# Order within a step of the first attention: column sum, transpose copy and normalisation moved

**Trace summary.** The page is one execution under the profiler, slowest core; times in us unless marked ns, Lnnn a source line. Parts: engine busy times, 40 slices in busy tenths (PEclk is TensorE's granted clock), DMA queues, the critical chain, the costliest instruction groups (busy, mean ns, idle before and its releaser), DMA issues.

```text
span 440.8 us, 7232 instructions
## 1 busy us (share of the span) xinstructions
PE 382.7 (87%) x2467; PEld 271.5 (62%) x2467; DVE 330.3 (75%) x585; ACT 264.8 (60%) x601; POOL 222.7 (51%) x222
## 2 busy tenths in 40 slices
PE   1898997588888998878689989999999999999996
PEld 1686786587777788766356655455545555555542
DVE  5876438877888887788677655888888888888832
ACT  2365375577877777876345764565555555555572
POOL 4629413643444444343320044766776677667751
PEclk9898898799999999999999876999999999999998
DMA  4000720710000000000000000000000000000000
GB/s 133 0 1 0 95 60 0 103 52 26 22 26 24 25 23 25 26 1 1 0 1 0 0 2 0 2 5 6 4 2 4 7 6 0 7 4 6 2 5 10
DMA packets 3156, 7.95 MB, mean 18 GB/s; under 512 B 752, under 2 KB 1136, under 8 KB 2960
## 3 DMA queue, kind: packets, MB, share of 16 engines
q1 hardware_dynamic: 3120, 7.49, 7.8%
HBM read 1.47 MB, written 0.59 MB: 5 GB/s over the span
## 4 chain that ended last, share of the span: by engine, by line
PE 63%; DVE 20%; issue 8%; ACT 4%; POOL 2%; DMA 1%; SPq 0%; DVEq 0%; POOLq 0%; ACTq 0%
PE ps L709 11%; PE ps L652 10%; PE ps L551 8%; PE ps L692 7%; PE ps L589 7%; DVE yb L1107 4%; PE ps L440 3%; PE ps L576 3%; DVE es L1195 3%; DVE small L1174 3%; PE ps L563 2%; PE ps L461 2%; PE ps L679 2%; PE ps L670 2%; PE ps L613 2%
## 5 line engine op out<-in xcount | busy, mean ns | idle before, releaser
L1174 DVE TENSOR_REDUCE small<-ps 128x1 f32<-128x512 f32 (+1 forms) x180 | 109.6, 633 | 34.3 <-PE ps L652 33.7
L932 ACT ACTIVATE ex<-ps 128x384 f32<-128x384 f32 x216 | 91.4, 495 | 61.3 <-PE ps L692 61.0
L421 POOL TENSOR_TENSOR es<-ex 128x384 f32<-128x384 f32 x58 | 60.3, 1039 | 81.3 <-PE ps L711 49.1
L402 POOL TENSOR_TENSOR rsum<-rsum,prob 128x576 f32<-128x576 f32 x36 | 48.7, 1353 | 66.5 <-DVE rsum L1128 66.5
L652 PE MATMUL ps<-kst,qst 96*128 96x512 f32 (+1 forms) x180 | 75.5, 443 | 1.7 <-DVE small L1174 1.3
L709 PE MATMUL ps<-ex,vst 128*32 128x384 f32 x432 | 62.9, 512 | 7.7 <-DVE es L1195 7.4
L424 POOL TENSOR_TENSOR es<-es,ex 128x384 f32<-128x384 f32 x58 | 60.1, 1037 | 4.6
L711 PE MATMUL ps<-es,wts 128*32 128x384 f32 x144 | 62.0, 513 | 0.0
L652 PEld LDWEIGHTS ps<-kst,qst 96*128 96x128 f32 x180 | 33.5, 196 | 44.8 <-DVE small L1174 30.3
L589 PE MATMUL ps<-wts,rsum 128*120 128x128 f32 x252 | 36.3, 285 | 20.4 <-DVE yb L1107 15.7
L692 PE MATMUL ps<-qst,kst 98*128 98x384 f32 x216 | 52.3, 351 | 1.8 <-ACT qst L921 1.8
(11 more groups left out here) (147 smaller groups left out, 597.1 us busy)
## 6 DMA issues: line engine op xcount, KB each, us to landing
prob<-prob SPq DMA_DIRECT2D x12, 252.0 KB, 2.8
mrest<-mst SPq DMA_DIRECT2D x6, 144.0 KB, 5.8
wts<-in_w SPq DMA_DIRECT2D x1, 857.5 KB, 6.3
mst<-mst SPq DMA_DIRECT2D x4, 192.0 KB, 4.6
x<-in_x SPq DMA_DIRECT2D x2, 288.0 KB, 4.5
out<-res SPq DMA_DIRECT2D x12, 48.0 KB, 1.5
wh<-wl SPq DMA_DIRECT2D x4, 108.0 KB, 3.9
wrst<-wl SPq DMA_DIRECT2D x6, 36.0 KB, 2.2
```

Of the source, the lines that this page charges most:

```text
L402: nc.gpsimd.tensor_tensor(row_sums(r), row_sums(r), down, ALU.add).then_inc(S["row_sum"], 1)
L421: own(nc.gpsimd.tensor_tensor(v, ex[:, k % EX], ex[:, (k + 1) % EX], ALU.add))
L932: A(ex[:, k % EX], ps[:, 3 + k % 4, 0:CH], ACT.Exp).then_inc(S["s_exp"], 1)
L1174: V.reduce_max(mx[:, n % 2, t, u:u + 1], ps[:, k % 2, 0:MAXU[u][1]], AX.X).then_inc(S["a_max"], 1)
```

**Timings so far.**

| what | value |
|---|---|
| time, median of 3 runs | 443.13 us (436.55 to 443.43) |
| the profiled execution's own time | 442.62 us |
| its span | 440.8 us |
| busy share PE / DVE / ACT / POOL | 87% / 75% / 60% / 51% |
| granted TensorE clock, mean | 0.953 |
| scores of the first attention, first and last | 47.6 to 186.4 us |
| transposes, first and last | 77.0 to 210.6 us |
| maxima (L1086): idle before them, released by the scores | 33.7 us |

**Computes.**

```python
embed_w = prelu(conv1x1(x, Wa, ba), aa)
match_in = prelu(conv1x1(x, W1, b1), a1)
raw_w = extract_patches(embed_w, 6, 2)          # values: one 6x6 patch for each of 576 keys
ref = prelu(conv1x1(mean2x2(x), W2, b2), a2)
w = extract_patches(ref, 3, 1)
wn = w / maximum(sqrt(sum(w * w)), 1e-4)        # keys
xp = extract_patches(match_in, 3, 1)            # queries
yi = softmax(10 * wn @ xp.T, axis=keys)         # 576 x 2304 for each image
yt = conv_transpose(yi, raw_w, stride=2)
yd = conv(yt, Wd, stride=2) + bd
x = x + yd / 6                                  # on the group-normalised x, then the second block:
x = x + softmax(q.T @ k) v                      # ordinary attention over 2304 positions
```

**Patch.** In VectorE's step the first column sum comes ahead of the maximum and the second stays where both stood. In ScalarE's step the transpose copy and the (now absent) normalisation come ahead of the exponential. The lags of transposes, column sums, products and final rows are one step shorter; the placing of the product stands last in ScalarE's step and takes tile s - 7 in step s, where TensorE multiplies that tile in its step s + 1. POOL normalises every tile.

```diff
-SUM_LAG, TR_LAG, COL_LAG, PV_LAG, FINAL_LAG = 5, 7, 8, 9, 10
+SUM_LAG, TR_LAG, COL_LAG, PV_LAG, FINAL_LAG = 5, 6, 7, 8, 9
...
             for step in range(NT + PV_LAG):
+                r = step - TR_LAG
+                if 0 <= r < NT:
+
+                    t, c = r % QT // HL, SUM_ORDER[r % HL]
+                    act.wait_ge(S["tr_mm"], r + 1)
+                    if r == 0:
+                        act.wait_ge(S["w_ready"], B)
+                        act.wait_ge(S["rows_in0"], ROWS_IN)
+                        act.wait_ge(S["m_ready"], 3 * B)
+                    if r >= QT:
+                        act.wait_ge(S["col_sum"], min(r - QT + HL + 1, QT))
+                    nc.scalar.copy(yt[:, :, c, :, WL * t:WL * t + WL],
...
                 if step < NT:
...
                       accum_out=zsum[:, step % QT:step % QT + 1]).then_inc(S["exp_done"], 1)
-                n = step - 1
-                if 0 <= n < NT and norm_on_act(n):
...
-                r = step - PV_LAG
+                r = step + 1 - PV_LAG
...
-                r = step - TR_LAG
-                if 0 <= r < NT:
...
+            def first_column_sum(r):
+
+                t, c = r % QT // HL, SUM_ORDER[r % HL]
+                w0, w1 = columns(t)
+                n = WL - 1 if t == 0 else WL
+                dve.wait_ge(S["tr_copied"], r + 1)
+                if r >= 2:
+                    dve.wait_ge(S["pv_mm"], r - 1)
+                right = ps[0:KT, 4:6].rearrange("p k f -> p (k f)")[:, 0:7 * P] \
+                    .rearrange("p (k h w) -> p k h w", h=HH, w=WL)[:, 2:7, :, WL - n:WL]
+                V.tensor_tensor(yb[:, r % 2, :, :, 0:n], right, yt[:, 1:6, c, :, w0:w0 + n], ALU.add)\
+                    .then_inc(S["col_part"], 1)
+
+            def second_column_sum(r):
...
+                dve.wait_ge(S["col_part"], r + 1)
+                k = 0 if t else 1
+                V.tensor_tensor(o[:, :, :, k:n], o[:, :, :, k:n], yt[:, 0:5, c, :, w0 + k - 1:w0 + n - 1], ALU.add)\
+                    .then_inc(S["col_sum"], 1)
+
             for step in range(NT + FINAL_LAG + 1):
+                r = step - COL_LAG
+                if 0 <= r < NT:
+                    first_column_sum(r)
                 if step < NT:
                     dve.wait_ge(S["scores"], step + 1)
...
-                r = step - COL_LAG
                 if 0 <= r < NT:
...
+                    second_column_sum(r)
...
 def norm_on_act(step):
 
-    return step % 2 == 1
+    return False
```

More of the change, by code:

```diff
@@ L835, in _ @@
             for step in range(NT + PV_LAG):
+                r = step - TR_LAG
[9 more added lines that the diff above has]
+                    nc.scalar.copy(yt[:, :, c, :, WL * t:WL * t + WL],
+                                   ps[0:KT, 4:6].rearrange("p k f -> p (k f)")[:, 0:7 * P]
+                                   .rearrange("p (k h w) -> p k h w", h=HH, w=WL)).then_inc(S["tr_copied"], 1)
+                n = step - 1
+                if 0 <= n < NT and norm_on_act(n):
+                    gi, hl = n // HL, TILE_ORDER[n % HL]
+                    act.wait_ge(S["rz_ready"], n + 1)
+                    v = prob[:, gi % 2, hl + 1, 1:HS + 1]
+                    A(v, v, ACT.Copy, scale=rz[:, n % QT:n % QT + 1]).then_inc(S["norm_act"], 1)
                 if step < NT:
@@ L1081, in add_up @@
                 own.wait()
+            def first_column_sum(r):
[10 more added lines that the diff above has]
+            def second_column_sum(r):
+                t, c = r % QT // HL, SUM_ORDER[r % HL]
+                w0, w1 = columns(t)
+                n = WL - 1 if t == 0 else WL
+                o = yb[:, r % 2]
+                if t == TW - 1:
+                    own(V.tensor_tensor(o[:, :, :, n:n + 1], yt[:, 1:6, c, :, w1 - 1:w1], yt[:, 0:5, c, :, w1 - 2:w1 - 1],
+                                        ALU.add))
+                dve.wait_ge(S["col_part"], r + 1)
+                k = 0 if t else 1
+                V.tensor_tensor(o[:, :, :, k:n], o[:, :, :, k:n], yt[:, 0:5, c, :, w0 + k - 1:w0 + n - 1], ALU.add)\
+                    .then_inc(S["col_sum"], 1)
             for step in range(NT + FINAL_LAG + 1):
+                r = step - COL_LAG
+                if 0 <= r < NT:
+                    first_column_sum(r)
                 if step < NT:
```

**Effect.** Change in run time: -1.0%.

The time fell from 441.54 to 434.88 us (medians of 13 runs each, 436.12 to 443.8 and 431.92 to 437.84). The ratio is 0.9895, with a 95% interval of 0.986 to 0.993; it leaves out runs over 1.5% above the fastest of their kernel, which are six of the kernel before and none of the changed one, and so it is nearer to 1 than the quotient of the medians, 0.985. The forecast was 430 us, from 423 to 438, and 13 us less than before. The time lies in that range and the direction held; the size did not, as the gain is 6.7 us by the medians and 4.6 us by the ratio.

A forecast was written before the change was run, and what follows sets the result against it. It took a TensorE wait loop, no engine full, to bound the first attention: 12 us from the steady steps, about 2.9 from the drain, against 1 to 2 at the start; 13 us less in all, 430 us, from 423 to 438.

The forecast's parts named there:

- This part of the forecast: Steady first attention: TensorE idles 0.62 us of a 3.80 us step until the first column sum frees banks; the change breaks that loop.
- 0.45 less than now; over 27 steps 12 us: Steady first attention: a new loop of 6.7 us over two steps, 3.35 us a step, saving 12 us over 27 steps.
- no engine was full: Steady first attention: no engine full; TensorE's waits before its transposes, 15.2 us from 80 to 187 us, the most to gain.
- the start: First copy holds back an exponential while the second image's weights are finished: an estimated loss of 1 to 2 us, once.
- the loop through VectorE's sums: New two-step loop: copy 0.94, VectorE's step 3.08, 0.2 to POOL, its row sum 1.31, 0.15, transposes 1.00; 6.7 us.
- it had room: POOL, idle 2.54 us before its row sum, has room for ScalarE's normalisations; not counted in the sum.
- The drain: Shorter lag takes one step out of the drain: transposes, copy and first sum, a gain of about 2.9 us.
- The way to a slower kernel: Copy serial with VectorE's whole step, 4.02 us, 0.22 more over 27 steps: 449 us; chance 0.03 of slower by over 2%.

**Why the prediction was right in direction and too large.**

**The main cause.** In the kernel before, TensorE's transposes waited for the column sum that frees their PSUM banks, and this sum stood on VectorE behind the maximum, which waits for TensorE's scores: a closed loop of 3.80 us a step (a step handles one tile), with 0.62 us of it TensorE's idle time. Moving the sum ahead of the maximum broke the loop; plain steps, those without a product for a final row of the first image, fell to 3.38 to 3.41 us. With this sum alone put back behind the maximum and everything else of the change kept, the plain step was 3.79 to 3.80 us and the time 442.32 us, against 434.88 with the change and 441.54 before it. This part of the forecast was right, and the shorter lags and the lighter ScalarE brought no gain without it.

**The step that failed** was the term "0.45 less than now; over 27 steps 12 us". The profiles show 6.64 us over the 24 steps from the twelfth to the last maximum. The term was mis-sized in three places:

- *Six of the steps were not bound by that loop alone.* Those that carry the first image's final-row products took 3.94 us before and 3.98 after. TensorE is full there in both kernels (scores, product, transposes and final row make 3.95 us without a gap). The forecast said that no engine was full, from the sum of the transposes' waits over 80 to 187 us, 15.2 us. Split by stretches, none of these waits lies between 141 and 164 us, and 3.69 us of them are one wait at the start. The six steps cost 6 x (0.45 + 0.05) = 3.0 us of the term. Cutting the products to an eighth brought these steps to 3.64 us and the time to 431.41 us. Below TensorE's limit lay a second one: in the kernel before the same cut brought them only to 3.78 us, so the change was worth 0.14 us in each even there, and in the changed kernel VectorE's addition of the final row then held TensorE in three of the six.
- *Three of the 27 steps belong to the start*, before the twelfth maximum, where the change loses. 3 x 0.45 = 1.35 us.
- *The plain step came to 3.40 us on the mean, not 3.35,* 0.385 less than before, so 18 x 0.065 = 1.2 us. The forecast took the loop through VectorE's sums, said of POOL that it had room, and put its normalisations at nothing. But the new order puts POOL's normalisation beside two VectorE sums with both operands in SBUF instead of one that reads PSUM. It grew from 0.74 to 1.83 us, and the loop now runs through it: copy, first sum, maximum, reciprocal, normalisation, row sum, transposes, about 6.8 us over two steps. With the normalisation cut to 1 row of 24 the plain steps fell to 3.22 to 3.26 us, next to TensorE's own 3.21, and the time to 430.05 us.

12.15 - 3.0 - 1.35 - 1.2 = 6.6 us, which is what the 24 steps gave.

**The drain and the start** were forecast as a gain of about 2.9 us and a loss of 1 to 2. The drain is what follows the last tile's scores up to the second group norm, the start what lies before the twelfth tile. Taken by the maxima they are 2.73 and 2.45 us. But the maximum now stands behind the first sum and so starts about 0.6 us later in its step, and this is counted in both. By the starts of TensorE's scores they are 2.10 and 1.87 us: the drain gave 0.8 us less than forecast, and the start cost what was forecast, but by luck, as its reason was another.

The forecast blamed an exponential held back by ScalarE's first copy of the transposes. With that copy put behind the exponential the time stayed at 434.55 us, and the twelfth maximum came 48.14 us after the first, against 48.18. The trace shows what holds: with the lag one step shorter, the second transposes, which wait for the first copy (80.68 us, when the second image's weights are done) and its column sum, stand ahead of scores that the kernel before issued ahead of them. POOL's row sum, which they need too, ended with the column sum at 82.39 us; with the normalisation cut it ended 0.47 us sooner, and the transposes still waited for the column sum. The shorter lag so took at the start most of what it gave in the drain. This is read from the traces; no run changed the lag alone. How much of the loss is TensorE's clock stays open as well: the mean granted clock from 80 to 90 us was 0.59 in the changed kernel, and in the runs with the reciprocal ahead of the maximum and with the normalisation cut, where it was 0.83, the way from the first maximum to the twelfth took 47.23 and 46.54 us in place of 48.18. The kernel before took 45.73 us at 0.66.

**The way to a slower kernel**, the copy serial with VectorE's whole step (4.02 us a step, 449 us), did not occur.

**What to carry to other kernels.**

When a wait is broken, list for every stretch what would end last next, and count only the steps in which that lies lower: here the same wait summed over the stage, 15.2 us, hid a single long wait at the start and six steps with a full TensorE and a second limit right under it. A move on one engine changes its neighbours on another in time, so look at which operand memories the operations that newly run side by side read. The shorter pipeline lag was paid here at the start for most of what it gave in the drain. And to price a stretch, measure it between events that the change has not moved: between maxima, which moved by 0.6 us, both the start and the drain looked larger.

**What the runs showed of the hardware.**

POOL and VectorE hold each other up when VectorE adds two SBUF operands. POOL's 128x576 normalisation took 0.74 us beside a sum with one PSUM operand and 1.74 to 2.00 us in the steady steps of the changed kernel, beside the second column sum and the row sum. VectorE's second column sum took 0.81 us when it started first. With the reciprocal ahead of the maximum the normalisation started 0.10 us ahead of it; then the normalisation took 0.74 us and the sum 1.31. POOL's row sum, which reads two SBUF operands itself, kept its 1.31 us beside VectorE's first column sum, which reads one operand from PSUM.

In every plain step of the changed kernel two such VectorE sums in a row held the normalisation up until both were over. Cut to 24 elements a partition it still took 1.27 to 1.50 us in plain steps, and in one of them that was read closely it ended 0.07 us after the second sum. This is no rule without exception: with the reciprocal ahead of the maximum, five plain steps had the normalisation start 0.02 to 0.04 us before the first of the two sums; it took 1.39 us, the first sum 0.82 and the second 1.21, so POOL came between the two. What decides this no run here shows.

The Trainium skill, page "SBUF — State Buffer", section "Summary: rules for kernel authors", says that the second one to issue fully blocks until the first finishes. The trace agrees nearly: after both sums were over the full normalisation needed 0.54 us more, not its 0.74. Where the other 0.20 us went the trace does not tell.
